# A vision tower with delta-rule recurrence, attention and experts on one core: keys spread by masked copies, the recurrence output produced transposed, the first triangular solve on VectorE, and new orders of work on all engines

### What is the reference?

```python
h = tok(x)                       # patches @ W.T + b
h = h + attn(layernorm(h))       # attn(x) = x + out
h = h + ffn(layernorm(h))
# attn: q, k, v = silu(normed @ W), q and k l2-normed per head, beta = sigmoid(normed @ Wb)
def step(S, inp):
    qt, kt, vt, bt = inp
    pred = einsum('bhk,bhkv->bhv', kt, S)
    vd = bt[..., None] * (vt - pred)
    S = S + kt[..., None] * vd[..., None, :]
    return S, einsum('bhk,bhkv->bhv', qt, S)
o = o * rsqrt(mean(o * o) + 1e-05) * o_norm_w      # per head of 128
out = o.reshape(B, T, H * DV) @ Wo
# ffn: q, k with bias and rope, softmax over 16 tokens, then
x1 = layernorm(x + attn_out, g1, be1)
comb = weights of the top 2 of softmax(x1 @ Wg + bg)
y = gelu(x1 @ W1[e] + b1[e]) @ W2[e] + b2[e]
return layernorm(x1 + sum_e comb * y, g2, be2)
```

### What does the change do?

- The keys of a tile are no longer spread by DMA. ScalarE copies them four times out of PSUM, each time scaled on each partition by a column of zeros and ones (`C_HEAD`), into `kx`; the scores are then 16 matmuls on 64 rows each, in two banks.
- The recurrence output is computed transposed (the operands of the matmul are swapped). The squares are summed over the partitions by matmuls with a column of ones. Each head's output projection goes to a place of its own, and VectorE adds the four to `hres`, each times its scalar. The four transposes of `on` and the scaled copies are gone.
- The first solve runs on VectorE; GpSimd only makes its roots. The second stays on GpSimd.
- The multiplication of the probabilities and the addition of `be1` move from VectorE to GpSimd, the residual's scaling from VectorE to ScalarE. `sm` and the turned queries have two buffers; `x1T` has its own.
- The slots are gone: each engine has a list of single steps, from the embedding to the last gate, in an order of its own. SyncE's order of transfers is new as well.

```diff
+    c[:, C_HEAD:C_HEAD + 4] = p[:, None] % 64 // MD == np.arange(4)[None, :]
...
-            def keys_spread(t):
-
-                sp.wait_ge(S["qkT_ready"], t + 1)
-                if t >= 1:
-                    sp.wait_ge(S["score_mm"], t)
-                into = kexp.rearrange("p (g h k) -> p g h k", g=2, h=8)
-                keys = qkT[:, 256:512].rearrange("p (g k) -> p g k", g=2)
-                for h in range(8):
-                    sp.dma_start(into[MD * h:MD * h + MD, :, h, :], keys[MD * h:MD * h + MD, :, :]).then_inc(S["kexp_in"], 16)
...
+            products_out(1)
+            problems_in(1)
+            sp.wait_ge(S["sq_ready"], NT)
+            w1_load(0)
+            values_out(0)
+            values_in(0)
+            w1_load(1)
+            values_out(1)
+            values_in(1)
+            solved_out(1)
+            solved_in(1)
+            for t in range(2, NT):
+                values_out(t)
+                values_in(t)
+                w1_load(t)
+                if t < 6:
+                    w2_load(t + 2)
+            sp.wait_ge(S["o_mm"], NT)
+            for t in range(NT - 1):
+                if t < 4:
+                    w2_load(t)
+                rows_kept(t)
...
+            def key_roots():
+
+                pool.wait_ge(S["diag_ready"], 1)
+                inv_root(small_sol[0][:, 112:128], small_sol[0][:, 96:112], 16, "root_ready")
+
...
+            def probabilities(t):
+                pool.wait_ge(S["prob"], 2 * t + 2)
+                pool.tensor_tensor(heads16(sm[t % 2]), heads16(sm[t % 2]), rep(recs[:, :, None], [P, MH, 32]),
+                                   ALU.mult).then_inc(S["prob_ready"], 1)
+
...
+            query_squares(1); query_squares(2); query_squares(3); patch_root(4); patch_root(5); patch_root(6)
+            patch_root(7); residual_scalars(1); key_roots(); query_squares(4); query_squares(5)
+            query_squares(6); query_squares(7); mixed_root(0); root3(0); mixed_root(1); solve_begin(); root3(1)
+            rope_a(0); mixed_root(2); eliminate(15, 12); eliminate(11, 8); root3(2); rope_a(1); eliminate(7, 4)
+            mixed_root(3); eliminate(3, 1); solve_end(); root3(3); rope_a(2); probabilities(0); add_bo(0)
+            add_bo(1); add_bo(2); add_bo(3); probabilities(1); rope_a(3); mixed_root(4); root4(0)
...
+                act.activation(osq, bank(0), ACT.Square).then_inc(S["osq_ready"], 1)
+
+            def mixed_out(t):
+                act.wait_ge(S["o_mm"], t + 1)
+                act.activation(oT, bank(0), ACT.Copy, scale=cols[:, ONW:ONW + 1]).then_inc(S["oT_ready"], 1)
+
...
+            def queries_out(t):
+                act.wait_ge(S["qkT_mm"], t + 1)
+                if t >= 2:
+                    act.wait_ge(S["score_mm"], t - 1)
+                act.copy(qT[t % 2], bank(1, 0, D)).then_inc(S["qT_ready"], 1)
+
+            def keys_out(t):
+
+                act.wait_ge(S["qkT_mm"], t + 1)
+                if t >= 1:
+                    act.wait_ge(S["score_mm"], t)
+                keys = bank(1, D, 2 * D).rearrange("p (g k) -> p g k", g=2)
+                for a in range(4):
+                    last = act.activation(kx[:, :, a, :], keys, ACT.Copy, scale=con[:, C_HEAD + a:C_HEAD + a + 1])
+                last.then_inc(S["keys_ready"], 1)
+
...
+            rates(5); silu_qk(6); silu_v(6); turned_qk(5); turned_qk(6); rates(6); silu_qk(7); silu_v(7)
+            turned_qk(7); rates(7); exp_table(); squares(0); mixed_out(0); squares(1); mixed_out(1)
+            turned_n3(0); values_out(0); squares(2); mixed_out(2); turned_n3(1); queries_out(0); keys_out(0)
+            values_out(1); squares(3); mixed_out(3); turned_n3(2); values_out(2); keys_out(1); queries_out(1)
+            exponents(0); turned_n3(3); queries_out(2); keys_out(2); exponents(1); values_out(3)
+            turned_probs(0); squares(4); weighed(0); mixed_out(4); queries_out(3); keys_out(3); exponents(2)
+            turned_probs(1); weighed(1); squares(5); mixed_out(5); turned_probs(2); exponents(3); turned_n3(4)
...
+            def mixed_values(t):
+                pe.wait_ge(S["xf_in"], 16 * 8 * (t // 4 + 1))
+                pe.wait_ge(S["v_act"], t + 1)
+                if t >= 1:
+                    pe.wait_ge(S["h2_ready"], H * t)
+                else:
+                    pe.wait_ge(S["h_ready"], NT)
+                for h in range(H):
+                    g = 4 * t + h
+                    mm = pe.matmul(bank(0, h * DV, (h + 1) * DV), values[t][:, h * DV:(h + 1) * DV],
+                                   xf[:, g * P:(g + 1) * P], start=True, stop=True)
+                mm.then_inc(S["o_mm"], 1)
+
+            def square_sums(t):
+                pe.wait_ge(S["osq_ready"], t + 1)
+                for h in range(H):
+                    mm = pe.matmul(bank(7, h, h + 1), osq[:, h * P:(h + 1) * P], ones, start=True, stop=True)
+                mm.then_inc(S["oss_mm"], 1)
+
+            def mix_out(t):
+                if t == 0:
+                    pe.wait_ge(S["ffnw_in"], 16 * 7)
+                pe.wait_ge(S["osq_ready"], t + 1)
+                pe.wait_ge(S["oT_ready"], t + 1)
+                for h in (2, 3, 0, 1):
+                    if h == 0:
+                        pe.wait_ge(S["orv_ready"], t + 1)
+                    mm = pe.matmul(head_bank(h), oT[:, h * P:(h + 1) * P], wo_a[:, h, :], start=True, stop=True)
+                mm.then_inc(S["wo_mm"], 1)
+
...
+            def scores(t):
+                if t == 0:
+                    pe.wait_ge(S["mask_ready"], 2)
+                    pe.wait_ge(S["tanh_ready"], NT)
+                    pe.wait_ge(S["n2T_ready"], NT)
+                else:
+                    pe.wait_ge(S["centre"], 2 * t)
+                for b in range(2):
+                    pe.matmul(bank(3 + b, 0, 256), maskb[0:2, 0:P], maskb[0:2, P:P + 256], start=True, stop=False,
+                              skip_group_check=True)
+                pe.wait_ge(S["qT_ready"], t + 1)
+                pe.wait_ge(S["keys_ready"], t + 1)
+                for g in range(2):
+                    for b in range(2):
+                        r = slice(64 * b, 64 * b + 64)
+                        for j in range(4):
+                            mm = pe.matmul(ps[32 * j:32 * j + 32, 3 + b, g * P:(g + 1) * P],
+                                           qT[t % 2][r, g * P + 32 * j:g * P + 32 * j + 32],
+                                           kx[r, g, :, 32 * j:32 * j + 32], start=False, stop=True, skip_group_check=True)
+                mm.then_inc(S["score_mm"], 1)
+
...
+            project_v(3); turn_qk(3); embed(4); key_products(3); embed(5); project_beta(3); embed(6)
+            turn_norm(4); embed(7); project_qk(4); project_v(4); turn_qk(4); turn_norm(5); project_beta(4)
+            key_products(4); turn_norm(6); project_v(5); turn_norm(7); project_qk(5); project_beta(5)
+            project_qk(6); project_v(6); turn_qk(5); turn_qk(6); project_beta(6); project_qk(7); key_products(5)
+            project_v(7); turn_qk(7); key_products(6); project_beta(7); mixed_values(0); key_products(7)
+            square_sums(0); mix_out(0); mixed_values(1); square_sums(1); turn_n3(0); mix_out(1); attn_qk(0)
+            attn_v(0); mixed_values(2); square_sums(2); turn_n3(1); mix_out(2); turn_ropes(0); attn_v(1)
+            mixed_values(3); attn_qk(1); scores(0); square_sums(3); turn_n3(2); attn_v(2); turn_ropes(1)
+            mix_out(3); scores(1); attn_qk(2); turn_n3(3); turn_ropes(2); turn_probs(0); attn_v(3); attn_qk(3)
+            scores(2); mixed_values(4); weigh_values(0); square_sums(4); turn_ropes(3); attn_out(0); mix_out(4)
+            turn_probs(1); scores(3); weigh_values(1); mixed_values(5); attn_out(1); square_sums(5)
+            turn_probs(2); mix_out(5); turn_n3(4); weigh_values(2); turn_x1(0); attn_qk(4); attn_out(2)
+            mixed_values(6); attn_v(4); square_sums(6); gates(0); turn_n3(5); turn_ropes(4); mix_out(6)
+            attn_v(5); attn_qk(5); mixed_values(7); turn_x1(1); turn_probs(3); scores(4); square_sums(7)
+            gates(1); weigh_values(3); turn_n3(6); turn_ropes(5); mix_out(7); attn_out(3); attn_v(6); attn_qk(6)
+            scores(5); turn_n3(7); turn_ropes(6); attn_v(7); turn_x1(2); turn_probs(4); attn_qk(7); scores(6)
+            weigh_values(4); gates(2); attn_out(4); turn_x1(3); turn_probs(5); gates(3); weigh_values(5)
+            turn_ropes(7); attn_out(5); turn_probs(6); turn_x1(4); scores(7); weigh_values(6); gates(4)
...
+            def solve_begin():
+                dve.wait_ge(S["g_in"], 16)
+                dve.tensor_scalar(diag, problem[0][:, 0:256:SEQ + 1], 1e-6, None, ALU.add).then_inc(S["diag_ready"], 1)
+                dve.wait_ge(S["beta_in"], 16)
+                solve_link(dve.tensor_scalar(rate, th, 0.5, 0.5, ALU.mult, ALU.add))
+                dve.wait_ge(S["diag_ready"], 1)
+                solve_link(dve.reciprocal(gain, diag))
```

(156 more changed lines are left out.)

750 lines of the change are left out of this document (276 added, 474 removed).

### Where does the old version spend its time?

One profiled execution on the slowest core, in us unless ns is written; L12 is line 12 of the kernel. 1 busy time (PEld: TensorE's weight loads), 2 busy tenths in 40 slices (PEclk: granted clock), 3 DMA queues, 4 the chain that ended last, 5 costly groups with the idle time before them and its releaser, 6 DMA issues.

```text
span 513.9 us, 7469 instructions
## 1 busy us (share of the span) xinstructions
PE 400.5 (78%) x2447; PEld 309.7 (60%) x2448; DVE 201.6 (39%) x505; ACT 152.9 (30%) x433; POOL 147.0 (29%) x215
## 2 busy tenths in 40 slices
PE   3899899266666096966876536899999999999992
PEld 3754654243343064634534324799999999999981
DVE  3433222113425024633642666633323332233386
ACT  3344124222323033423311110244333443344300
POOL 6120138317435023313301001133333333231102
PEclk9999899658768559979866655799999999999997
DMA  8990100231331403353554900111101110111142
GB/s 268 312 226 2 21 21 3 38 107 23 100 101 28 107 1 53 97 185 62 164 190 103 352 16 20 14 42 39 41 31 41 31 41 31 41 31 31 61 134 72
DMA packets 62734, 42.15 MB, mean 82 GB/s; under 512 B 36380, under 2 KB 57583, under 8 KB 62711
## 3 DMA queue, kind: packets, MB, share of 16 engines
q1 hardware_dynamic: 60390, 35.96, 25.3%
q0 software_dynamic: 2176, 5.77, 3.9%
q10 hardware_dynamic: 144, 0.13, 0.1%
HBM read 31.97 MB, written 8.82 MB: 79 GB/s over the span
## 4 chain that ended last, share of the span: by engine, by line
PE 59%; SPq 14%; DMA 8%; DVE 8%; POOL 4%; issue 4%; ACT 2%; POOLq 0%; DVEq 0%; ACTq 0%
PE ps L1079 16%; PE ps L1089 16%; PE ps L801 9%; SPq L404 7%; PE ps L785 4%; SPq L394 4%; PE ps L982 3%; DMA work<-xgT 3%; DMA values<-wv_a 3%; SPq L387 2%; PE ps L992 1%; PE ps L1054 1%; DMA w<-in_x 1%; DMA solved<-w 1%; PE ps L944 1%
## 5 line engine op out<-in xcount | busy, mean ns | idle before, releaser
L1089 PE MATMUL ps<-w,work 128*128 x368 | 83.3, 379 | 0.7 <-DVE work L1436 0.7
L1089 PEld LDWEIGHTS ps<-w,work 128*128 128x128 f32 x368 | 68.1, 190 | 9.4 <-issue 1.1
L464 POOL TENSOR_TENSOR misc<-misc 128x1 f32<-128x1 f32 (+2 forms) x40 | 29.3, 733 | 119.5 <-DVE misc L1149 46.2
L745 ACT ACTIVATE work<-ps,cols 128x128 f32<-128x128 f32 x184 | 49.9, 382 | 44.4 <-PE ps L1079 44.3
L1079 PEld LDWEIGHTS ps<-xgT,work 128*128 128x128 f32 x352 | 41.0, 192 | 1.3 <-issue 0.8
L574 POOL DMA_INDIRECT sq<-mixture_x,slot_tok x23 | 23.2, 1008 | 64.8 <-PE ps L1068 47.5
L1079 PE MATMUL ps<-xgT,work 128*128 128x128 f32 x352 | 41.2, 275 | 0.6 <-DVE xgT L1430 0.6
L580 POOL DMA_INDIRECT choices_y<-work,slot_row x21 | 20.8, 991 | 67.8 <-DVE work L1436 67.8
L1079 PE MATMUL ps<-xgT,wqk_a 128*128 128x128 f32 x192 | 38.3, 282 | 0.6 <-DVE xgT L1430 0.6
L1079 PE MATMUL ps<-xgT,wv_a 128*128 128x128 f32 x192 | 38.1, 281 | 0.0
L1430 DVE COPY xgT<-ps 128x256 f32<-128x256 f32 x23 | 9.8, 425 | 69.0 <-PE ps L1068 69.0
(11 more groups left out here) (223 smaller groups left out, 677.4 us busy)
## 6 DMA issues: line engine op xcount, KB each, us to landing
w<-in_L_ffn_W SPq DMA_DIRECT2D x16, 1024.0 KB, 5.6
w<-in_x SPq DMA_DIRECT2D x6, 512.0 KB, 8.0
choices_y<-w SPq DMA_DIRECT2D x1, 2048.0 KB
w<-choices_y SPq DMA_DIRECT2D x8, 256.0 KB, 4.7
values<-wv_a SPq DMA_DIRECT2D x32, 32.0 KB, 1.6
work<-values SPq DMA_DIRECT2D x32, 32.0 KB, 2.4
work<-xgT SPq DMA_DIRECT2D x64, 16.0 KB, 1.9
out<-w SPq DMA_DIRECT2D x8, 128.0 KB, 1.7
```

The source lines that it names most:

```text
L464: pool.tensor_tensor(dst, src, negh[:, 0:n], ALU.pow).then_inc(S[sem], 1)
L745: last = act.activation(gT[u][:, f * P:(f + 1) * P], bank(2 * u + f // 4, f % 4 * P, f % 4 * P + P), ACT.Gelu, bias=cols[:, ds(e * FC + (B ...
L1089: mm = pe.matmul(bank(6, 0, D), gT[u][:, f * P:(f + 1) * P], w2[:, ds(e * (FC * D) + f * D, D)], start=(f == 0), stop=(f == FC - 1))
```

### How fast was the old version?

| | |
|---|---|
| median of 3 runs | 518.89 us (517.25 to 518.9) |
| the profiled execution: its own time | 515.7 us |
| its span in the trace | 513.9 us |
| TensorE busy | 400.5 us (78%) |
| VectorE busy | 201.6 us (39%) |
| ScalarE busy | 152.9 us (30%) |
| GpSimd busy | 147.0 us (29%) |
| mean granted TensorE clock | 0.855 of full speed |
| chain that ended last, by engine | PE 59%, SyncE's queue 14%, DMA 8%, DVE 8%, POOL 4%, issue 4%, ACT 2% |

### Did it help?

Change in run time: -16.3%.

The changed kernel took 434.94 us (median of 4 runs, 432.68 to 440.94), the kernel before 518.89 us (517.25 to 521.15). The ratio is 0.8365, with a 95% interval of 0.831 to 0.842, so some 84 us are gone. The forecast was 459 us with a range from 438 us: the direction was right, the size too small. The profiled execution spans 430.8 us, against 513.9.

A forecast was written before the change was run, and what follows sets the result against it. The kernel was taken to wait on a ring through the key DMAs, and TensorE's work to set the middle part afterwards. Sum: 518.9 - 53 (middle part) - 7 (first solve) = 459 us, range 438 to 486 us.

The forecast's parts named there:

- the ring through the keys: Middle part: scores wait in every period for keys spread by DMA behind the value transfers, 18.8 us between scores.
- TensorE's own work would set the middle part, at 110 us busy: Middle part after the change: TensorE's work bounds it, 110 us busy at a somewhat higher clock, before 132.3 us.
- 123 us as what stays at the old clock: Middle part: about 123 us of TensorE's 132.3 us busy time stay, before a somewhat higher clock is counted.
- TensorE would be filled to three quarters: Middle part: with more independent work TensorE is busy three quarters of the time, so about 147 us instead of 200.
- the 64% of the 26 us ahead of the middle part: Stretch from 74 to 100 us: TensorE busy 16.7 of 26 us, the comparison for the assumed three quarters.
- the opening gives 7 us: Opening: some 35 dependent operations of the first solve cost half on VectorE, so about 7 us come off.
- VectorE comes to 90 us and doesn't bind: Middle part: VectorE, with four adds a tile for one, is busy about 90 us and is not the limit.
- routing and experts stay: From 324 us: the experts' part, 178.7 us busy of 190 at clock 0.98, is unchanged, and so is the routing.
- The way it could have come out slower: Five engine orders mismatch, second solve holds tile 4, last weight loads hold the experts: 525 us; chance of slower 0.03.
- the 60 us lost again: Whole kernel, slower case: late items, second solve and weight loads eat the 60 us gained, giving 525 us.

### Why was the prediction right in its direction and too small in its size?

The main cause of the 84 us is the pair of new order and key copies in the middle part, and neither does it alone. The middle part, from the first matmul of the recurrence output to the last gate, took 200.1 us before. With all the new operations, key copies among them, but the old slots it took 190.6 us (granted clock 0.73; the kernel 492.6 us). With the new order but the keys spread by transfers it took 174.9 us (clock 0.74; the kernel 476.1 us). With both it took 132.1 us (clock 0.87; the kernel 434.9 us). With the copies alone in the kernel before, the kernel took 510.2 us, beside 520.1 us of the kernel before on the same chip. The opening gave another 14.9 us.

Taking the ring through the key transfers (18.8 us a tile) out of the slots uncovers others of nearly the same length. In the kernel before with eight key copies on ScalarE a period was 19.1 us, the copies themselves, 2.9 us of it, among its steps. With all the new operations in slots it was 19.45 us, through hand-overs between TensorE, VectorE and GpSimd, with no transfer in it.

Point by point:

- **That the kernel waits on the ring through the keys, in every period.** Half right. The ring was there, and in the new order it would cost 41 us. But as the one thing that sets the middle part it was named wrongly: without it, in the old slots, only 9 to 10 us come off. And one period of the seven waited for something else: it took 34.3 us, with TensorE idle for 12.8 us until the second solution landed, a wait that the forecast didn't price and the new order removed.
- **That TensorE's own work would set the middle part, at 110 us busy.** Right in size, 107.3 us, but by luck: two errors cancelled. The forecast put 123 us as what stays at the old clock, without a row for it. With the new operations in the old slots TensorE was busy for 134.3 us at a granted clock of 0.73, as much as the 132.7 us of the kernel before: the scores fell from 15.5 to 8.8 us and the transposes (5.4 us) are gone, but the sums of squares by a column of ones cost 10.5 us and the projections took longer. Most of the fall to 107.3 us is the clock, which rose more than forecast: 134.3 x 0.73 / 0.87 is 112.7, an estimate, as the mean clock also counts idle time. The same projection with 512 columns took 3.73 us in the slots, where the granted clock was 0.50, and 1.88 us after, where it was 1.00, a factor of two, as between the clock's two levels of 1.2 and 2.4 GHz. The waits of the slots cost twice, once as idle time and once in the clock of what follows them. The Trainium skill, "TensorE: Matmul & The Clock Gate", section "Part 1: The HAM clock gate", says that a monitor sets the clock by how busy the engine has recently been; the trace agrees (0.73 at 70% busy, 0.87 at 81%, on the same matmuls).
- **That TensorE would be filled to three quarters, so that the middle takes 147 us.** This step failed by size: 107.3 of 132.1 us is 81%, and the middle part took 132.1 us. The share was put a little above the 64% of the 26 us ahead of the middle part, where TensorE waited 7.7 us for the first solve; it said nothing of how well tiles side by side fill each other's waits. That is 15 of the 24 us missed: 11 by the share, 4 by the busy time (107.3 for 110 us).
- **That the opening gives 7 us.** This step failed too: it gave 14.9 us. The solve's duration was priced well, 10.3 us on VectorE (64.96 to 75.25 us) for 17 us on GpSimd, of which 2.9 us were a power function that GpSimd now computes beside VectorE. But the forecast priced only that, and put the opening's new order at nothing. The new order starts the solve 10.7 us earlier and keeps TensorE busy for 24.3 of the 24.7 us between 60 us and the recurrence, for 29.75 of 39.66 before. With the first solve back on GpSimd, in the new order, the recurrence starts only 3.1 us later (and the kernel takes 444.1 us), beside a spread of 2.7 us between kernels with the same opening. So about 3 us are the solve's and about 12 the order's, where the forecast had 7 and 0; together that is 8 of the 24 us missed.
- **That VectorE comes to 90 us and doesn't bind.** Right: 87.6 us busy of 132.1, although its steps are links of the chain between two matmuls.
- **That routing and experts stay.** Right: 190.5 us before and 190.3 us after, from the first expert matmul to the end.
- **The way it could have come out slower (late items of one engine, the second solve, the last weight loads; 525 us).** None of it came at that size. The second solve's result is no longer waited for by TensorE, but its steps on GpSimd, ahead of a root, stand on the chain that ended last from 115.2 to 118.7 us, and TensorE's longest wait for a late item, 5.3 us, comes behind them. In the slots with the new operations the wait for the solution was 7.2 us, and with the elimination left out the slots still took 473.5 to 485.1 us. The weights didn't hold the experts: from the last gate to the first expert matmul it is 23.7 us, before 23.6. The sum of this rival doesn't come out either: 459 us and the 60 us lost again are 519 us, and 6 us of the 525 have no term.

What still binds after is TensorE itself, and at 155 to 186 us the values' round trip through DRAM, whose first half lands after 4.4 to 6.4 us where it took 1.6 us before. TensorE's one wait of length at its end is 3.9 us. The round trip shares its queue and the DMA engines with the weight loads, which now fall into a shorter stretch. That these are the cause is argued, not shown: no run moved them.

### What carries over to other kernels?

When a period of a software pipeline is long, write down the second longest ring before pricing the removal of the longest; if the two are near each other, removing one gives little; here it also took an order that lets several tiles run side by side (200.1 us to 190.6 or 174.9 us by one of the two, to 132.1 us by both). Price matmuls of a starved stretch at the clock that they will have once it is filled, and don't take the fill of one stretch for another. Look at when the critical piece of an opening starts, and not only at how long it takes: here the order gave about 12 us and the shorter piece about 3.

### What did the runs show of the hardware?

- Scores as sixteen matmuls of 64 rows by 32 columns against 128 columns, in two banks, took 1.10 us for one tile at a granted clock of 0.50 and 0.67 us at 1.00; before, eight of 128 rows by 32 columns against 256 columns took 1.93 us at 0.50. So the new form is worth 1.93 to 1.10 us and the clock the rest. At a granted clock of 1.00 the eight records of four full matmuls against 128 columns took 1.05 us, 0.13 us each, and the 32 records of the scores 0.02 us each, so several of them ran side by side. The Trainium skill, "TensorEngine Tiling (Array Packing)", section "Key Properties", says that tiles of the array work in parallel; the 0.67 us agree. The Trainium skill, on the same page, "TensorEngine Tiling (Array Packing)", section "Restrictions and Gotchas", says that different row tiles write to different banks; the kernel does so, and no run here shows the other case.

```profile
204.22:206.15 1.93, 1.93 (x17) 0.66 (x17) 0.00 (x0) 0.00 (x0) 0.00 (x0) 0.50 0.87 189
200.60:201.70 1.10, 1.10 (x34) 0.72 (x33) 0.00 (x0) 0.19 (x1) 0.00 (x0) 0.50 0.98 335
141.59:142.18 0.59, 0.59 (x33) 0.39 (x34) 0.56 (x2) 0.30 (x1) 0.00 (x0) 1.00 0.88 354
```

The rows are the scores of one tile in the kernel before, with the new operations in the old slots, and after the change: stretch, its length, busy time of TensorE, its weight loads, VectorE, ScalarE and GpSimd, then granted clock, DMA share, GB/s.

- Sums over partitions by matmuls with a single column cost as much as matmuls with 128 columns: a tile's four (eight records) took 1.05 us at full clock, and so did the four of the recurrence output; over eight tiles of the changed kernel they took 9.2 us.
- A dependent step of the solve on 15 to 64 elements took 0.17 to 0.23 us on VectorE (one of them 0.52) and 0.21 to 0.33 us on GpSimd (one of them 0.41), where the power function on 16 elements took 2.9 us.
